# Top-32 attention: the search starts on the first half of the keys, the last contexts go to other banks in another order, the first gather waits for one token list

## The chip, the cores and the metric

One core of a Trainium2 chip. The metric is the device time of one execution in microseconds, lower is better. Engines: PE (matrix multiply), DVE (vector), ACT (scalar), POOL (GpSimd), SP (which issues most of the transfers).

## The reference, cut to what matters

Two layers with an attention and a feed-forward block each, for 4 batches of 512 tokens of width 256 and 1601 context rows. The change touches two places. The second layer's cross attention keeps, for each of 4 heads and each token, only the 32 largest of 1601 scores:

```
Q = (x_text @ Wq).reshape(Bb, Tt, H, DH)
K = (x_vision @ Wk).reshape(Bb, Gg, H, DH)
scores = jnp.einsum('bthd,bghd->bhtg', Q, K) / np.sqrt(DH).astype(np.float32)
scores = jnp.where(vision_mask[:, None, None, :], scores, -jnp.inf)
topv, topi = jax.lax.top_k(scores, K_TOP)
probs = jax.nn.softmax(topv, axis=-1)
attn = jnp.zeros_like(scores).at[bi, hi, ti, topi].set(probs)
attn_mean = attn.mean(axis=1)
V = x_vision @ Wv
c_t = jnp.einsum('btg,bgd->btd', attn_mean, V)
```

`c_t` then scales and shifts what goes through a long convolution and a feed-forward block. The other place is the first layer's feed-forward block, where each token goes to 2 of 8 experts; the kernel gathers the tokens of an expert in blocks of 128.

## The kernel before

Each engine has a program of its own, with waits and semaphores written out by hand; an engine runs its program in order. After a setup and the first layer's attention come the expert blocks, and then four batches one after the other, each with the top-32 attention, the convolution, the feed-forward block and a second attention.

**Expert blocks.** SP loads 39 token lists in order (L665), counted by `tokens_first` (the first 4) and `tokens_rest`. POOL gathers the rows of block i (L803). It waits for `tokens_first` ahead of block 0 and for `tokens_rest`, all the other 35 lists, ahead of block 4. PE turns a block (L1478) and runs its matmuls.

**Top-32 attention.** A batch has 4 tiles of 128 tokens and 4 heads, so 16 pairs of tile and head, numbered n and called heads here. PE makes the scores in steps m (`scores`, L1575 and L1578): a step holds two heads and one half of the keys, 0 to 799 or 800 to 1600, in banks 0 to 3 of the matmul memory. ACT copies each step to the score buffer (`score_out`, L1072) and counts `s1_ready`; step m + 1 goes into the same banks and waits for this copy. The first four steps stand among the 13 value matmuls of the batch (L1537), whose results ACT copies too (L1099), in the order of the program: the fourth score copy comes behind all 13 value copies.

DVE then finds the 32 largest in two stages. `search(n, k)` takes the eight largest of each part of 60 keys (L2370, 27 parts); `k` runs over 7 steps that hold parts 0 to 2, 3 to 6, 7 to 10, 11 to 14 and so on. The selection takes the 32 largest of the 216 candidates in 7 steps (L2385, L2387). The search of head n + 1 is interleaved with the selection of head n, step by step. Head 0's search stands alone ahead of the loop.

Behind the selection, ACT makes the exponentials (L1109) and, for even heads, marks the kept keys and counts them (L1114); for odd heads DVE marks and counts (L2409). PE sums the count over the tokens (`count`, L1589), ACT copies it (L1120, `count_ready`), and DVE's `settle(n)` waits for it, loads it into a register and branches on it, before `weight(n)` (L2356, L2358). In an even head n, `settle(n - 1)` and `weight(n - 1)` stand inside the selection, ahead of step 4's search; in an odd one behind its marks. In PE's program `count(n)` stands behind `scores(n + 4)`. POOL applies marks (L856) and sums heads (L848), for the last two heads DVE does (L2420, L2422, `p1_added`).

When a tile's four heads are summed, PE turns the mean probabilities (`turn_probs`, L1599: 13 chunks of keys, in banks 4 to 7), ACT copies them in four groups (`attn_turned`, L883 and L879, `aT_ready`), PE multiplies them with the values (`context`, L1607; each of two halves of the width sums over 13 chunks, 26 matmuls, in bank 4), and ACT copies the result (`context_out`, L1076, `ctx_ready`). Turning the next tile waits for that copy, as bank 4 is used again. Behind the last tile's contexts come `film` (L1647) and the rest of the batch, and SP's loads for it.

Of the kernel before, what the change touches and what calls it, by code (L numbers as in the profile page):

```python
# [12 lines left out]
ACT = mybir.ActivationFunctionType  # L13
AX = mybir.AxisListType

P = 128
NBATCH, SEQ, DIM = 4, 512, 256
QUARTER = 32
TILES = SEQ // P
DCH = DIM // P  # L20
GKEYS, DCTX = 1601, 192
CTXCH = 2
KCH = (GKEYS + P - 1) // P
KW = [min(P, GKEYS - P * k) for k in range(KCH)]
# [13 lines left out]
H1, D1, TOPK = 4, 32, 32  # L38
# [3 lines left out]
STEPS = [((0, 400), (400, 400)), ((800, 401), (1201, 400))]  # L42
PART = 60
PARTS = [(c, min(PART, GKEYS - c)) for c in range(0, GKEYS, PART)]
MASKED = 3.0e38

NSTATE = 64
# [25 lines left out]
def program(nc, a, dbg=None):  # L73
    ctx = ExitStack()
    with ctx:
# [10 lines left out]
        def nth(b, s, n):  # L86

            return per_batch[s.num] * b + n
# [43 lines left out]
        tokens = sb("tokens", [P, BLOCKS, 2])  # L132
# [34 lines left out]
        ps = ctx.enter_context(nc.psum_tensor("ps", [P, 8, 512], F32))  # L167
# [86 lines left out]
        attnT = at(o, [KCH, P]); o += KCH * P  # L254
        v1 = at(o, [KCH, DIM]); o += KCH * DIM
# [11 lines left out]
        c_tT = at(ARENA - 1024, [DCH, SEQ])  # L267
# [80 lines left out]
        taken_rows = nc.dram_tensor("taken_rows", [SLOTS, 2], F32).ap()  # L348
# [16 lines left out]
        def once(name):  # L365
            return early.enter_context(nc.semaphore(name))
# [17 lines left out]
        batch_ended = once("batch_ended")  # L384
        stored = once("stored")
        blocks_ready = once("blocks_ready")
        tokens_first = once("tokens_first")
        tokens_rest = once("tokens_rest")
        w_loaded = once("w_loaded")
# [71 lines left out]
        s1_ready = sem("s1_ready", 16)  # L461
# [14 lines left out]
        aT_ready = sem("aT_ready", 16)  # L476
        ctx_half = sem("ctx_half", 8)
        mask_loaded = sem("mask_loaded", 16)
        mask_ready = sem("mask_ready", 1)
        ctx_ready = sem("ctx_ready", 4)  # L480
# [53 lines left out]
        def _(sp):  # L534
# [127 lines left out]
            sp.wait_ge(scattered, nth(NBATCH - 1, scattered, 128))  # L662
            for i in range(BLOCKS):
                row = sp.value_load(rows_of[0:1, i:i + 1], min_val=0, max_val=SLOTS - P)
                sp.dma_start(tokens[:, i, :], taken_rows[bass.ds(row, P), :]).then_inc(tokens_first if i < 4 else tokens_rest, 16)  # L665
            for i in range(BLOCKS):
                sp.wait_ge(y_ready, i + 1)
                sp.dma_start(y_rows[i * P:(i + 1) * P, :], y_out[:, i % 2, :]).then_inc(y_stored[i % 2], 16)
# [72 lines left out]
        def _(pool):  # L741
# [53 lines left out]
            pool.wait_ge(xs_spilled, 16 * NBATCH)  # L795
            for i in range(BLOCKS):
                if i == 0:
                    pool.wait_ge(tokens_first, 16 * 4)
                if i == 4:
                    pool.wait_ge(tokens_rest, 16 * (BLOCKS - 4))  # L800
                if i >= 4:
                    pool.wait_ge(xb_turned, i - 3)
                G.indirect_dma_start(xb[:, i % 4, :], None, x_rows,  # L803
                                     bass.IndirectOffsetOnAxis(ap=tokens[:, i, 0:1].bitcast(I32), axis=0)).then_inc(gathered[i % 4], 16)
# [82 lines left out]
        def _(act):  # L887
            A = nc.scalar.activation
# [28 lines left out]
            with act.Fori(0, NBATCH) as b:  # L917
# [8 lines left out]
                for g in range(DCH):  # L926
                    A(q_f[:, g, :], ps[:, 6 + g, :], ACT.Identity, bias=bq0[:, g:g + 1], scale=D0 ** -0.5)
                    ins = A(q_p[:, 0, g, :], ps[:, 6 + g, :], ACT.Identity, bias=bq0[:, g:g + 1], scale=D0 ** -0.5)
                ins.then_inc(in_q_read, 1)
                n = 0  # L930
# [130 lines left out]
            for b in range(NBATCH):  # L1061
# [11 lines left out]

                def context_out(t):
                    act.wait_ge(ctx_half, nth(b, ctx_half, DCH * (t + 1)))
                    A(c_tT[:, :, t * P:(t + 1) * P], ps[:, 4, 0:DCH * P].rearrange("p (c q) -> p c q", q=P), ACT.Copy).then_inc(ctx_ready, 1)  # L1076

                def probs_used(n):

# [95 lines left out]
        def _(pe):  # L1175
# [20 lines left out]
            with pe.Fori(0, NBATCH) as b:  # L1196
# [7 lines left out]
                n = 0  # L1204
# [357 lines left out]
            for b in range(NBATCH):  # L1562
# [29 lines left out]
                def turn_probs(t, chunks):  # L1592

                    pe.wait_ge(p1_added, nth(b, p1_added, (H1 - 1) * (t + 1)))
                    if t >= 1:
                        pe.wait_ge(aT_ready, nth(b, aT_ready, 4 * t))
                        pe.wait_ge(ctx_ready, nth(b, ctx_ready, t))
                    for k in chunks:
                        ins = tr(ps[0:KW[k], 4 + k // 4, (k % 4) * P:(k % 4 + 1) * P], p_mean[:, t % 2, k * P:k * P + KW[k]], ident[:, :])  # L1599
                        if k % 4 == 3 or k == KCH - 1:  # L1600
                            ins.then_inc(aT_done, 1)

                def context(t, c):

                    pe.wait_ge(aT_ready, nth(b, aT_ready, 4 * t + 4))
                    for k in range(KCH):
                        ins = mm(ps[:, 4, c * P:(c + 1) * P], v1[0:KW[k], k, c * P:(c + 1) * P], attnT[0:KW[k], k, :],  # L1607
                                 start=(k == 0), stop=(k == KCH - 1))
                    ins.then_inc(ctx_half, 1)

# [20 lines left out]
                context(TILES - 2, 1)  # L1631
                pe.wait_ge(count_ready, nth(b, count_ready, TILES * H1))
                turn_probs(TILES - 1, range(KCH))
                for c in range(DCH):
                    context(TILES - 1, c)


                pe.wait_ge(ctx_ready, nth(b, ctx_ready, TILES))
# [143 lines left out]
        def _(dve):  # L1782
# [538 lines left out]
            for b in range(NBATCH):  # L2321
# [41 lines left out]
                def search(n, k):  # L2363

                    if n < NH:
                        if k == 0:
                            dve.wait_ge(s1_ready, nth(b, s1_ready, n // 2 * 2 + 2))
                        for j in range(len(PARTS) * k // steps_of, len(PARTS) * (k + 1) // steps_of):
                            c0, w = PARTS[j]
                            ins = V.max(cand[:, n % 2, 8 * j:8 * j + 8], s_sb[:, n % 6, c0:c0 + w])  # L2370
                        if k == steps_of - 1:
                            ins.then_inc(cand_ready, 1)
# [258 lines left out]
```

## Time and profile before

| | |
|---|---|
| median of 3 runs | 2830.28 us (2820.78 to 2838.3) |
| profiled execution, its time | 2834.18 us |
| its span, from first to last instruction | 2832.3 us |
| busy in the span | PE 81%, DVE 52%, ACT 52%, POOL 32% |
| chain that ended last | PE 45%, DVE 22%, POOL 11%, issue 9%, ACT 6%, DMA 4% |
| one batch's search and contexts, from the first score copy to the last context copy, first batch | 1155.6 to 1304.6 us |

Times in the rows are microseconds from the start of the span. A line number is one of the kernel before. A row of the timeline gives start, duration, engine, line, operation, output and inputs, how many instructions were merged, and in brackets the idle time ahead of it with the instruction that ended it. The releaser is inferred; "issue" is said where none was found. Register loads, branches and waits are not counted as work.

### The profile page before, as it was taken

The page shows a single profiled execution, that of the slowest core. Times are in us where ns is not written, and L with a number is a line of the kernel's source. Part 1 is how long each engine was busy: PE and PEld are TensorE (multiplying, and loading weights), DVE is VectorE, ACT ScalarE, POOL GpSimd, SP SyncE. Part 2 cuts the span into 40 slices and gives each one's busy share as a digit, 9 for nine tenths or more (in the row PEclk, how much of TensorE's full clock was granted, in tenths as well). Part 3 has the DMA queues.
Part 4 walks back from the last instruction along what each step waited for, and adds up shares of the span by engine and source line. Part 5 has one row for each costly group of instructions (what it writes and reads, how often), then busy time and mean ns, then how long its engine had stood idle before and what let it go on. Part 6 is the DMA issues. An engine that isn't in the chain of part 4 may idle for free.

```text
span 2832.3 us, 36690 instructions
## 1 busy us (share of the span) xinstructions
PE 2282.7 (81%) x12668; PEld 1294.6 (46%) x12668; DVE 1464.3 (52%) x4386; ACT 1459.8 (52%) x2268; POOL 916.9 (32%) x473
## 2 busy tenths in 40 slices
PE   0566999999965999768898668998668999678897
PEld 0423132323223665446555446556346556356565
DVE  8865012121231121696565696564795564894663
ACT  2243877777841222582266671375681366671374
POOL 2122001010101111372086471095471094460193
PEclk9988999999977999768999769999769999669998
DMA  1145743534151112103024103023103023103022
GB/s 57 45 156 167 124 66 62 90 47 61 53 209 27 45 47 69 45 1 123 0 43 52 46 1 123 1 46 49 45 1 123 1 51 47 36 1 115 0 31 45
DMA packets 176518, 166.53 MB, mean 59 GB/s; under 512 B 84049, under 2 KB 147153, under 8 KB 176305
## 3 DMA queue, kind: packets, MB, share of 16 engines
q1 hardware_dynamic: 168816, 154.73, 23.3%
q0 software_dynamic: 7504, 9.35, 1.8%
q8 instruction: 103, 1.69, 0.3%
q14 instruction: 95, 0.77, 0.1%
HBM read 131.88 MB, written 32.32 MB: 58 GB/s over the span
## 4 chain that ended last, share of the span: by engine, by line
PE 45%; DVE 22%; POOL 11%; issue 9%; ACT 6%; DMA 4%; SPq 2%; another core or an unknown queue 1%; DVEq 1%; POOLq 0%; ACTq 0%
DVE sb_xnT L2370 5%; PE ps L1314 5%; POOL sb_arena L735 5%; PE ps L1325 5%; POOL sb_xtn L733 4%; ACT sb_arena L966 3%; PE ps L1607 2%; PE ps L1496 2%; PE ps L1676 2%; PE ps L1728 2%; PE ps L1515 2%; PE ps L1509 2%; PE ps L1746 2%; PE ps L1656 2%; PE ps L1665 2%
## 5 line engine op out<-in xcount | busy, mean ns | idle before, releaser
L966 ACT ACTIVATE sb_arena<-ps 128x1024 f32<-128x1024 f32 x416 | 402.9, 1021 | 116.3 <-PE ps L1314 113.3
L2370 DVE MAX8 sb_xnT<-sb_arena 128x8 f32<-128x60 f32 (+1 forms) x1728 | 246.7, 205 | 33.1 <-ACT sb_arena L1072 33.1
L2531 DVE TENSOR_REDUCE sb_arena<-ps 128x2 f32<-128x1024 f32 x128 | 156.2, 1223 | 202.1 <-PE ps L1746 201.9
L1314 PE MATMUL ps<-sb_arena 96*128 96x512 bf16 x832 | 235.0, 388 | 23.7 <-ACT sb_arena L966 11.1
L1575 PE MATMUL ps<-sb_arena,sb_xnT 32*128 32x400 f32 (+1 forms) x512 | 161.6, 717 | 111.5 <-ACT sb_arena L1072 107.6
L856 POOL TENSOR_TENSOR sb_arena<-sb_arena 128x1601 f32<-128x1601 f32 x56 | 176.3, 3148 | 164.4 <-DVE sb_arena L2358 160.9
L1325 PE MATMUL ps<-sb_arena 128*32 128x512 f32 x1664 | 225.1, 613 | 1.4 <-ACT sb_arena L966 1.4
L735 POOL TENSOR_TENSOR sb_arena<-sb_arena,sb_xtn 128x1024 f32<-128x1024 f32 (+1 forms) x112 | 208.8, 1865 | 8.8
L791 POOL DMA_INDIRECT taken_rows<-sb_taken,sb_slots x32 | 31.2, 976 | 547.1 <-DVEq L2123 538.6
L1157 ACT ACTIVATE sb_arena<-ps 128x512 f32<-128x512 f32 x256 | 151.9, 593 | 89.5 <-PE ps L1714 89.1
L733 POOL TENSOR_TENSOR sb_arena<-sb_arena 128x1024 f32<-128x1024 f32 (+1 forms) x16 | 24.1, 1507 | 534.0 <-DVEq L2488 528.7
L1163 ACT ACTIVATE sb_arena<-ps,sb_arena 128x512 f32<-128x512 f32 x256 | 176.2, 689 | 28.9 <-DVE sb_arena L2531 20.2
L733 POOL TENSOR_TENSOR sb_xtn<-sb_arena 128x1024 f32<-128x1024 f32 (+1 forms) x112 | 175.6, 1568 | 8.8
L1314 PEld LDWEIGHTS ps<-sb_arena 96*128 96x128 bf16 x832 | 57.9, 98 | 232.3 <-ACT sb_arena L966 203.0
L1714 PEld LDWEIGHTS ps<-sb_ident,sb_arena 128*128 128x128 f32 x1024 | 111.1, 142 | 112.6 <-issue 65.7
L1714 PE MATMUL ps<-sb_ident,sb_arena 128*128 128x128 f32 x1024 | 145.7, 283 | 10.6 <-ACT sb_arena L1163 10.3
L1728 PE MATMUL ps<-sb_arena 128*64 128x128 f32 x2048 | 141.2, 281 | 14.9 <-POOLq L869 14.9
L1746 PE MATMUL ps<-sb_arena 64*128 64x512 f32 x512 | 147.0, 654 | 2.7 <-ACT sb_arena L1149 2.7
L992 ACT ACTIVATE sb_ln_std<-sb_ln_mv,sb_eps 128x1 f32<-128x1 f32 x48 | 14.1, 294 | 236.0 <-DVE sb_ln_mv L2030 212.1
L1027 ACT ACTIVATE sb_arena<-ps 128x512 f32<-128x512 f32 x39 | 23.3, 598 | 218.0 <-PE ps L1509 218.0
L848 POOL TENSOR_TENSOR sb_arena<-sb_arena 128x1601 f32<-128x1601 f32 x40 | 129.6, 3241 | 8.7 <-ACT sb_arena L1092 8.7
L1607 PE MATMUL ps<-sb_arena 128*128 128x128 f32 (+1 forms) x832 | 127.1, 324 | 3.6 <-ACT sb_arena L879 3.6
(350 smaller groups left out, 4552.9 us busy)
## 6 DMA issues: line engine op xcount, KB each, us to landing
sb_arena<-k_spill SPq DMA_DIRECT2D x96, 208.0 KB, 7.9
sb_arena<-in_ctxT SPq DMA_DIRECT2D x12, 1601.0 KB, 7.4
sb_arena<-in_dft SPq DMA_DIRECT2D x5, 2048.0 KB, 7.5
k_spill<-sb_arena SPq DMA_DIRECT2D x12, 832.0 KB, 5.2
sb_arena<-in_w SPq DMA_DIRECT2D x16, 512.0 KB, 7.3
sb_arena<-in_idft SPq DMA_DIRECT2D x4, 2048.0 KB, 8.6
sb_arena<-in_wf SPq DMA_DIRECT2D x8, 1024.0 KB, 11.9
o_rows<-sb_arena SPq DMA_DIRECT2D x32, 256.0 KB, 2.3
```

The source lines that it names most:

```text
L733: link(eng.tensor_tensor(heads(tmp[:, :, 0:nh * D2] if e else v2[:, :, hs]), src, mix, ALU.mult))
L735: link(eng.tensor_tensor(v2[:, :, hs], v2[:, :, hs], tmp[:, :, 0:nh * D2], ALU.add))
L856: G.tensor_tensor(e, e, kept01[:, n % 2, 0:GKEYS], ALU.mult).then_inc(p1_kept, 1)
L966: A(probs0[:, 2 * (m % 4):2 * (m % 4) + 2, :], ps[:, 2 * (m % 2):2 * (m % 2) + 2, :], ACT.Exp).then_inc(pair_probs, 1)
L1163: A(p2[:, n % 4, :], ps[:, S2_BANKS[n % 4], :], ACT.Exp, bias=nmax2[:, t, h:h + 1], accum_out=sums2[:, t, h:h + 1]).then_inc(p2_ready, 1)
L1314: ins = mm(ps[:, 2 * (m % 2) + i, :], k_stack[0:NSPLIT, h, k * P:(k + 1) * P], q_stack[0:NSPLIT, h, :], start=True, stop=True)
L1325: ins = mm(ps[32 * j:32 * j + 32, 4 + q % 2, :], v0s[b % 2][:, k, h * V0W:(h + 1) * V0W], probs0[:, (4 * g + j) % 8, :], start=(k == 0), s ...
L1607: ins = mm(ps[:, 4, c * P:(c + 1) * P], v1[0:KW[k], k, c * P:(c + 1) * P], attnT[0:KW[k], k, :], start=(k == 0), stop=(k == KCH - 1))
L1714: ins = tr(ps[:, 2 + n % 2, j * P:(j + 1) * P], p2[:, n % 4, j * P:(j + 1) * P], ident[:, :])
L1728: ins = mm(ps[j * D2:(j + 1) * D2, 4 + pair % 2, t * P:(t + 1) * P], v2[:, k, h * D2:(h + 1) * D2], pT2[:, (2 * s + j) % 4, k * P:(k + 1) ...
L1746: mm(ps[:, S2_BANKS[n % 4], :], q2[half, pair, t * P:(t + 1) * P], kT2[half, pair, :], start=True, stop=True).then_inc(s2_done, 1)
L2370: ins = V.max(cand[:, n % 2, 8 * j:8 * j + 8], s_sb[:, n % 6, c0:c0 + w])
```

## The change

Three edits, independent of each other.

1. `search` no longer waits for both halves of a pair's scores ahead of step 0. It waits for the first half ahead of part 0 and for the second ahead of part 13, the first part that reaches past key 800.
2. The contexts of the last two tiles leave bank 4: those of tile 2 go to bank 0, those of tile 3 to banks 1 and 2, one for each half of the width. The turn of the last tile no longer waits for the copy of tile 2's contexts. The last tile's contexts run over the chunks in the outer loop and the halves in the inner one, and wait for each group of four chunks by itself. The contexts of tile 2 wait for the last score copy, which reads bank 0.
3. The first token list has a semaphore of its own, `tokens_zero`. The first gather waits for it alone, the second for the other three of the first four.

```diff
+SECOND_HALF = min(j for j, (c, w) in enumerate(PARTS) if c + w > STEPS[1][0][0])
...
-                sp.dma_start(tokens[:, i, :], taken_rows[bass.ds(row, P), :]).then_inc(tokens_first if i < 4 else tokens_rest, 16)
+                sp.dma_start(tokens[:, i, :], taken_rows[bass.ds(row, P), :]).then_inc(tokens_zero if i == 0 else tokens_first if i < 4 else tokens_rest, 16)
...
                 if i == 0:
-                    pool.wait_ge(tokens_first, 16 * 4)
+                    pool.wait_ge(tokens_zero, 16)
+                if i == 1:
+                    pool.wait_ge(tokens_first, 16 * 3)
                 if i == 4:
                     pool.wait_ge(tokens_rest, 16 * (BLOCKS - 4))
...
                 def context_out(t):
                     act.wait_ge(ctx_half, nth(b, ctx_half, DCH * (t + 1)))
-                    A(c_tT[:, :, t * P:(t + 1) * P], ps[:, 4, 0:DCH * P].rearrange("p (c q) -> p c q", q=P), ACT.Copy).then_inc(ctx_ready, 1)
+                    src = ps[:, 4 if t < TILES - 2 else 0, 0:DCH * P].rearrange("p (c q) -> p c q", q=P)
+                    A(c_tT[:, :, t * P:(t + 1) * P], ps[:, 1:1 + DCH, 0:P] if t == TILES - 1 else src, ACT.Copy).then_inc(ctx_ready, 1)
...
                         pe.wait_ge(aT_ready, nth(b, aT_ready, 4 * t))
-                        pe.wait_ge(ctx_ready, nth(b, ctx_ready, t))
+                        pe.wait_ge(ctx_ready, nth(b, ctx_ready, min(t, TILES - 2)))
...
                     pe.wait_ge(aT_ready, nth(b, aT_ready, 4 * t + 4))
+                    if t == TILES - 2:
+                        pe.wait_ge(s1_ready, nth(b, s1_ready, TILES * H1))
                     for k in range(KCH):
-                        ins = mm(ps[:, 4, c * P:(c + 1) * P], v1[0:KW[k], k, c * P:(c + 1) * P], attnT[0:KW[k], k, :],
+                        ins = mm(ps[:, 4 if t < TILES - 2 else 0, c * P:(c + 1) * P], v1[0:KW[k], k, c * P:(c + 1) * P], attnT[0:KW[k], k, :],
                                  start=(k == 0), stop=(k == KCH - 1))
...
                 turn_probs(TILES - 1, range(KCH))
-                for c in range(DCH):
-                    context(TILES - 1, c)
+                for k in range(KCH):
+                    if k % 4 == 0:
+                        pe.wait_ge(aT_ready, nth(b, aT_ready, 4 * (TILES - 1) + k // 4 + 1))
+                    for c in range(DCH):
+                        ins = mm(ps[:, 1 + c, 0:P], v1[0:KW[k], k, c * P:(c + 1) * P], attnT[0:KW[k], k, :],
+                                 start=(k == 0), stop=(k == KCH - 1))
+                        if k == KCH - 1:
+                            ins.then_inc(ctx_half, 1)
...
                     if n < NH:
-                        if k == 0:
-                            dve.wait_ge(s1_ready, nth(b, s1_ready, n // 2 * 2 + 2))
                         for j in range(len(PARTS) * k // steps_of, len(PARTS) * (k + 1) // steps_of):
                             c0, w = PARTS[j]
+                            if j in (0, SECOND_HALF):
+                                dve.wait_ge(s1_ready, nth(b, s1_ready, n // 2 * 2 + (1 if j == 0 else 2)))
                             ins = V.max(cand[:, n % 2, 8 * j:8 * j + 8], s_sb[:, n % 6, c0:c0 + w])
```

## Rows read from the trace of the kernel before

**Rows 1.** The page's costliest groups, DVE's search.

```profile
L2370 DVE MAX8 sb_xnT<-sb_arena 128x8 f32<-128x60 f32 (+1 forms) x1728 | 246.7, 205 | 33.1 <-ACT sb_arena L1072 33.1
```

**Rows 2.** The timeline, start of the first batch's search.

```profile
1155.62 1.50 ACT L1072 ACTIVATE sb_arena<-ps 128x1600 f32<-128x1600 f32 x1 [3.61 <-PE ps L1578]
...
1162.66 3.38 DVE L2370 MAX8 sb_xnT<-sb_arena 128x8 f32<-128x60 f32 x27 [6.07 <-ACT sb_arena L1072]
...
1164.86 1.50 ACT L1072 ACTIVATE sb_arena<-ps 128x1600 f32<-128x1600 f32 x1 [1.51 <-PE ps L1578]
...
1175.20 1.49 ACT L1072 ACTIVATE sb_arena<-ps 128x1604 f32<-128x1604 f32 x1
...
1176.72 0.47 DVE L2370 MAX8 sb_xnT<-sb_arena 128x8 f32<-128x60 f32 x3 [4.18 <-ACT sb_arena L1072]
...
1179.07 0.57 DVE L2370 MAX8 sb_xnT<-sb_arena 128x8 f32<-128x60 f32 x4
```

**Rows 3.** The timeline, first batch, from the fifth score copy to head 1's weight.

```profile
1181.59 1.50 ACT L1072 ACTIVATE sb_arena<-ps 128x1600 f32<-128x1600 f32 x1
...
1183.15 1.71 PE L1575 MATMUL ps<-sb_arena,sb_xnT 32*128 32x401 f32 x4 [1.66 <-ACT sb_arena L1072]
...
1186.79 0.19 PE L1589 MATMUL ps<-sb_ones,sb_arena 128*1 128x1 f32 x2
...
1187.02 0.16 ACT L1120 ACTIVATE sb_arena<-ps 1x1 f32<-1x1 f32 x1 [2.10 <-PE ps L1589]
...
1188.03 0.16 DVE L2356 RECIPROCAL sb_arena<-sb_arena 128x1 f32<-128x1 f32 x1 [0.46 <-issue]
```

**Rows 4.** The timeline, last batch, head 1's weight.

```profile
2443.07 0.16 DVE L2356 RECIPROCAL sb_arena<-sb_arena 128x1 f32<-128x1 f32 x1 [0.46 <-issue]
```

**Rows 5.** The chain in order of time (start, us, what), DVE in the first batch.

```profile
1220.29 0.38 DVE sb_arena L2385
...
1221.38 0.49 DVE sb_xnT L2370 x4
1221.87 0.29 DVE sb_arena L2385
```

**Rows 6.** The timeline, odd heads' weights without idle time, first and last of eight.

```profile
1261.66 0.16 DVE L2356 RECIPROCAL sb_arena<-sb_arena 128x1 f32<-128x1 f32 x1
...
2530.36 0.16 DVE L2356 RECIPROCAL sb_arena<-sb_arena 128x1 f32<-128x1 f32 x1
```

**Rows 7.** The timeline, end of the first batch's top-32 attention.

```profile
1293.06 1.89 DVE L2422 SCALAR_TENSOR_TENSOR sb_arena<-sb_arena 128x1601 f32<-128x1601 f32 x1
...
1295.07 0.38 ACT L1076 ACTIVATE sb_arena<-ps 128x256 f32<-128x256 f32 x1 [7.11 <-PE ps L1607]
...
1295.60 1.61 PE L1599 MATMUL ps<-sb_ident,sb_arena 128*128 128x128 f32 x13 [0.56 <-ACT sb_arena L1076]
1296.32 1.57 ACT L883 ACTIVATE sb_arena<-ps 128x512 f32<-128x512 f32 x3 [0.87 <-PE ps L1599]
...
1298.10 6.07 PE L1607 MATMUL ps<-sb_arena 128*128 128x128 f32 x52 [0.89 <-ACT sb_arena L879]
```

**Rows 8.** Windows, contexts alone (L1607): stretch, us, busy (count), granted clock, DMA.

```profile
core 0: us, PE busy (x) PEld busy (x), PEclk, DMA share, GB/s
1286.27:1295.03 8.76, 8.76 (x52) 8.57 (x52) 0.68 0.21 30
...
1298.10:1304.20 6.10, 6.07 (x52) 5.88 (x52) 1.00 0.02 4
```

**Rows 9.** The timeline, last tile's turn in the second and fourth batches.

```profile
1710.07 1.89 DVE L2422 SCALAR_TENSOR_TENSOR sb_arena<-sb_arena 128x1601 f32<-128x1601 f32 x1
...
1712.33 1.61 PE L1599 MATMUL ps<-sb_ident,sb_arena 128*128 128x128 f32 x13 [0.57 <-ACT sb_arena L1076]
...
2549.49 1.61 PE L1599 MATMUL ps<-sb_ident,sb_arena 128*128 128x128 f32 x13 [0.85 <-DVE sb_arena L2422]
```

**Rows 10.** The timeline, expert block 4: its gather and PE's turn of it.

```profile
903.15 0.95 POOL L803 DMA_INDIRECT sb_arena<-x_rows,sb_tokens  x1 [33.54 <-DMA sb_tokens<-taken_rows]
...
905.87 0.69 PE L1478 MATMUL ps<-sb_ident,sb_arena 128*128 128x128 f32 x2 [14.61 <-DMA sb_arena<-x_rows,sb_tokens]
```

More of the change, by code:

```diff
@@ L386, in program @@
         blocks_ready = once("blocks_ready")
+        tokens_zero = once("tokens_zero")
         tokens_first = once("tokens_first")
```

## The prediction, made before the change was run

> **What bounds the kernel now.** I read the page first, for which groups of instructions wait and on whom; then the timeline of one batch at the three places that the change touches; then the chain in order of time, to see whether the waits found there are on it. The page gives the group that the first edit is about: the 1728 small maximum searches on DVE (L2370) sat idle for 33.1 us, all of it for the score copies of ACT (L1072) [rows 1]. The timeline splits this: two waits a batch, in the first batch 6.07 us ahead of the very first search and 4.18 us ahead of the search of head 2 [rows 2]. A reader would now subtract them. What decides is the next thing that DVE waits for, and this is behind the two: in each batch the second weight (L2356, the one of head 1) starts after an idle time that the profile calls "issue", 0.46 us in the first batch and 0.46 in the last [rows 3, 4]. "Issue" is what is left when no releaser was found. The code names one: settle(1) waits for count_ready, then reads a register and branches, which are not counted as work. And ACT's copy of that count (L1120) starts 1.01 us ahead of the weight [rows 3]. So in the first part of a batch DVE follows ACT and PE, not the other way round.
>
> **The change part by part.**
>
> Search on the first half. Before, head 0's search needs both copies; now parts 0 to 12 need the first alone and part 13 (keys 780 to 839) waits for the second. DVE is free at 1162.66 - 6.07 = 1156.59, the first copy ends at 1155.62 + 1.50 = 1157.12, and 27 parts take 3.38 us, 0.125 each [rows 2]. So 13 parts, 1.63 us, go ahead of the wait. Head 2's search, interleaved with head 1's selection, waits likewise: its first half was copied from 1164.86 on, the second only at 1175.20 to 1176.69 [rows 2]. That copy does not move: ACT does it after the thirteen value copies that PE paces. DVE resumes at 1176.72 now, and step 3 of the search, whose third part is number 13, starts at 1179.07 [rows 2]; 1179.07 + 2 x 0.125 - 1176.72 = 2.6 us of work move ahead of this wait (it takes in the 1.63). If DVE kept that lead to the end of the stage it would be 4 x 2.6 = 10.4 us.
>
> It can't keep it. What is late next is the count of head 1. ACT copies score step 4 at 1181.59, which ends at 1183.09, and nothing ahead of it on ACT waits for DVE once the fourth copy is done; PE starts the following scores at 1183.15, released by that copy; the count of head 1 stands behind these scores in PE's queue and starts at 1186.79, ACT copies it at 1187.02, and DVE's weight starts at 1188.03 [rows 3]. DVE's own contribution to the count was long there. So the weight of head 1 stays at 1188.03 and the 0.46 in front of it, with the wait for head 0's count ahead of it, grows by up to 2.6. From there everything is as before. Gain: nothing, with both ends kept for the range: 0 and 10.4.
>
> The added wait. Each of 64 heads gets one more wait on DVE, in front of part 13, nearly always met already. Queued behind it are the rest of the search and the selection. The nearest row is the same wait in its old place: a 216-wide maximum ahead of it takes 0.38 until the next starts, the same maximum without it 0.29 [rows 5], so 0.09. From below: behind four parts there is also a wait (for a step of the selection), and four take 0.49, about 0.12 each [rows 5], no more than the 0.125 above; so 0. Where DVE waits at the weight anyway the cost is covered by that wait (0.46); the cover is gone in the pairs of heads whose odd weight shows no idle time. I count eight such pairs over the four batches (first and last of them in [rows 6]), 16 heads: 16 x 0.09 = 1.4 us. I take 1.4, as the wait itself is the nearest row; 0 and 64 x 0.09 = 5.8 are the ends.
>
> The Trainium skill (VectorE: DVE Perf Modes, section "The DRAIN you can't avoid") reports a chain of eight copies that took the same time with a semaphore after each and with one at the end: a semaphore costs nothing there. The rows above differ by 0.09 at one place; by the rule this term would be 0 and the sum 1.4 us lower.
>
> The last contexts. Now: the contexts of tile 2 run on PE as 52 matmuls; ACT copies them at 1295.07 (0.38); only then, at 1295.60, PE turns the last tile's probabilities (13 transposes, 1.61), as they go to the same bank [rows 7]. With bank 0 for these contexts, the turn waits for PE itself (52 matmuls end at 1295.03 [rows 8]) and for DVE's last sum (1293.06 + 1.89 = 1294.95 [rows 7]): start at about 1295.10, 0.50 earlier. Second: the last 52 context matmuls wait for all four copies of the turned probabilities, and start at 1298.10, 2.50 after the turn [rows 7]. In the new order four chunks suffice. The first copy starts 0.72 after the turn (1296.32) and three take 1.57 [rows 7], so the first is there some 1.3 after it; the turn itself ends 1.61 after it. PE comes free last: start at about 1.65 instead of 2.50, 0.85 earlier. The copies come every half microsecond, a group of 16 matmuls takes 16/52 x 6.07 = 1.9 us [rows 8], so PE never waits again. The number of matmuls and weight loads is the same; the wait for the last score copy, added ahead of tile 2's contexts, was met long before, since the scores run three heads ahead. In the first batch that is 1.35 us. In the second the sum ends at 1710.07 + 1.89 = 1711.96 and the turn starts at 1712.33: with a tenth for the handing-over some 0.28 earlier now, and 0.28 + 0.85 = 1.13. In the fourth DVE's sum already is the releaser (0.85 us of idle put down to L2422) [rows 9]: only 0.85. The third is as the first. Sum 1.35 + 1.13 + 1.35 + 0.85 = 4.7 us. What follows (film, transforms, the loads that SP issues when the contexts are done) hangs on these contexts and moves with them. From below: 0 if PE turns out slower at changing banks; from above 4 x 1.35 = 5.4.
>
> The first gather. It starts three token lists earlier. But the fifth gather waits for all 39 lists until 903.15, and PE sat idle 14.61 us in front of block 4 for it [rows 10]. The lists are issued in the same order, so block 4 starts when it did; the earlier blocks lengthen that gap. Gain 0.
>
> **The sum.** 0 - 4.7 + 1.4 + 0 = -3.3 us. On the profiled execution's 2834.2 us (its span of 2832.3 and 1.9 around it) that gives 2830.9; that execution is 3.9 above the median of the three runs, 2830.3. I predict for the median: 2830.3 - 3.3 = 2827. The three runs spread over 18 us, and 1% is 28 us, about what a measurement of this kernel can tell from no change.
>
> **The rivals.**
>
> DVE's lead stays. For it: the chain that the profile draws runs mostly through DVE in this stage, and eight pairs show no wait at the weight [rows 6]. Against: the pinned weight in every batch [rows 3, 4]. Time: 2830.3 - 10.4 - 4.7 + 1.4 = 2816.6, about 2817. Chance 0.15.
>
> The other side: the last contexts lose the full clock. The same 52 matmuls took 8.76 us at a granted clock of 0.68 and 6.07 at 1.00 [rows 8]. Should the new order, changing its output bank every few matmuls and stopping at four waits, run at the lower level, it costs 2.7 a batch, 10.8 in all: -3.3 + 10.8 = +7.5, 2838. It decides from 0.8 us a batch on. Against: PE's pauses get shorter, not longer. Chance 0.08.
>
> The added wait is on the path for all heads: -4.7 + 5.8 = +1.1, 2831. Against: DVE has idle time in most pairs. Chance 0.10.
>
> The change moves nothing that can be seen: the first and third edits for the reasons above, the second because PE pays at the bank change what it saves. 2830.3 + 1.4 for the wait is 2832. Chance 0.08.
>
> **How the numbers follow.** The forecast has 0.53, the four rivals 0.41, and 0.06 is for what I have not thought of. The range for 8 in 10 runs from 2814 (the kept lead, and some of the spread of the runs) to 2838 (the lost clock); the likeliest case alone spans 2822 to 2832. No case reaches 1% on either side, so within 1% has 0.94, and the unforeseen is shared, 0.03 on each side.
>
> **What would show it.** Right: the idle time of L2370 for L1072 falls from 33.1 to some 22 us and that of L2356 rises by about as much; the second L2356 of the first batch still starts 32.4 us after its first L1072 (1155.62 to 1188.03); the turn of the last tile starts right behind the contexts of tile 2, and the last contexts 1.6 to 1.7 us behind the turn, 6.1 long; PE's gap ahead of block 4 grows by a microsecond or so and ends as late after the scatter as before. Wrong: the second L2356 moves to 30 us behind that copy (the lead is kept); the last contexts take over 7 us (the clock); the spacing of weights without idle time grows by more than 0.2 us a pair (the waits).

## The result, and the profile after

The changed kernel takes 2823.22 us (median of 12 executions, 2816.4 to 2834.83), the kernel before 2831.78 in 12 executions beside it: a ratio of 0.9971, 95% interval 0.9957 to 0.9984, so 8.2 us less (4.5 to 12.2). The forecast was 2827, 3.3 less. The profiled execution spans 2823.1 us where that of before spans 2832.3. Cut at the same instructions, the 9.2 us between the two fall like this (four batches together):

| stretch | before | after | difference |
|---|---|---|---|
| start to the first score copy of batch 1 | 1155.62 | 1158.77 | +3.15 |
| first to fourth score copy | 72.64 | 71.00 | -1.64 |
| fourth score copy to the second weight (head 1) | 51.73 | 51.73 | 0.00 |
| second weight to the last weight | 410.92 | 410.40 | -0.52 |
| last weight to the film product | 54.68 | 48.85 | -5.83 |
| film product to the next batch's first copy, or the end | 1086.75 | 1082.35 | -4.40 |

Only the fifth line is the work of an edit. In the second line all of the 1.64 lies in batch 1, whose first scores ran partly at the lower clock before (granted clock 0.92 in this stretch, 1.00 after); in the last line the change touches nothing, and the 128 matmuls of the hidden layer in it took 63.1 us before and 59.4 after.

**The search.** The group of small maxima on the page, and the weights' reciprocal in the groups by line (busy, mean ns, idle time ahead of it and what ended most of it):

```profile
L2383 DVE MAX8 sb_xnT<-sb_arena 128x8 f32<-128x60 f32 (+1 forms) x1728 | 247.6, 206 | 19.2 <-ACT sb_arena L1076 19.2
L2369 DVE RECIPROCAL sb_arena<-sb_arena 128x1 f32<-128x1 f32 x64 | 10.4, 162 | 27.8 <-issue 15.2 <-ACT sb_arena L1125 11.7
```

The search now waits for 19.2 us in place of 33.1 [rows 1]. The weights, which idled 18.5 us before, idle 27.8: of 13.9 us saved, 9.3 are waited away there. Batch by batch it closes: in batches 2 to 4 the search waits 2.59 us less each, and the first two weights 2.48 more each. In batch 1 the weights too wait 2.49 more, but the search 6.08 less: DVE, free from 1156.59 on before [rows 2], was busy there with other work until 1161.49, so some 3.5 us of the shorter wait were never saved. The timeline of batch 1 behind the fourth copy (start, duration, idle time ahead in brackets; answers to [rows 2, 3]):

```profile
1176.73 1.49 ACT L1076 ACTIVATE sb_arena<-ps 128x1604 f32<-128x1604 f32 x1
1178.24 1.28 ACT L1114 ACT_TABLE_LOAD   x1
1178.26 0.34 DVE L2383 MAX8 sb_xnT<-sb_arena 128x8 f32<-128x60 f32 x2 [3.25 <-ACT sb_arena L1076]
...
1182.73 0.08 DVE L2422 DVE_READ_ACCUMULATOR sb_arena<-sb_arena 128x1 f32 x1
1183.06 0.16 ACT L1125 ACTIVATE sb_arena<-ps 1x1 f32<-1x1 f32 x1
...
1184.44 0.16 DVE L2369 RECIPROCAL sb_arena<-sb_arena 128x1 f32<-128x1 f32 x1 [1.63 <-issue]
1184.68 1.71 PE L1580 MATMUL ps<-sb_arena,sb_xnT 32*128 32x401 f32 x4 [1.66 <-ACT sb_arena L1076]
...
1188.32 0.19 PE L1594 MATMUL ps<-sb_ones,sb_arena 128*1 128x1 f32 x2
1188.55 0.16 ACT L1125 ACTIVATE sb_arena<-ps 1x1 f32<-1x1 f32 x1 [2.10 <-PE ps L1594]
1189.57 0.16 DVE L2369 RECIPROCAL sb_arena<-sb_arena 128x1 f32<-128x1 f32 x1 [1.31 <-ACT sb_arena L1125]
```

DVE's own work ahead of the first weight, which ends with the read of head 1's count, starts that read 6.00 us behind the start of the fourth copy. DVE then stands still for 1.63, until head 0's count, which ACT copied at 1183.06, has been read; at the second weight it stands for 1.31 more, where it stood 0.46 [rows 3], and the weight comes 12.84 us behind the copy. Before it was 12.83.

**The contexts.** PE, ACT and DVE at the end of batch 1's attention (answers to [rows 7, 8]), then PE's windows of the two groups of contexts (length, busy, granted clock), and last the film product of batch 1 before:

```profile
1287.71 8.71 PE L1614 MATMUL ps<-sb_arena 128*128 128x128 f32 x52
1294.49 1.89 DVE L2435 SCALAR_TENSOR_TENSOR sb_arena<-sb_arena 128x1601 f32<-128x1601 f32 x1
1296.48 1.61 PE L1604 MATMUL ps<-sb_ident,sb_arena 128*128 128x128 f32 x13
1297.21 1.57 ACT L887 ACTIVATE sb_arena<-ps 128x512 f32<-128x512 f32 x3 [0.37 <-PE ps L1604]
1297.93 6.00 PE L1645 MATMUL ps<-sb_arena 128*128 128x128 f32 x52
1304.40 1.12 PE L1660 MATMUL ps<-sb_arena 128*128 128x512 f32 x2 [0.47 <-ACT sb_arena L1081]
```

```profile
1287.71:1296.42 8.71, 8.71 (x54) 0.68 0.22 32
1297.93:1303.93 6.00, 6.00 (x54) 1.00 0.17 25
```

```profile
1304.65 7.13 PE L1647 MATMUL ps<-sb_arena 128*128 128x512 f32 x16 [0.47 <-ACT sb_arena L1076]
```

From the start of DVE's last sum to the film product it is 9.91, 9.91, 9.90 and 9.91 us in the four batches; before it was 11.59, 11.31, 11.53 and 11.03. The turn (L1604) now starts 1.98 to 1.99 behind that sum in every batch, and the contexts 1.45 behind the turn.

**The first gather.** POOL's gathers, SP's lists and PE's start on block 4 (answers to [rows 10]):

```profile
863.77 42.90 SPq L667 DMA_DIRECT2D sb_tokens<-taken_rows  x39
866.27 0.98 POOL L807 DMA_INDIRECT sb_arena<-x_rows,sb_tokens  x1 [9.41 <-DMA sb_tokens<-taken_rows]
869.62 0.96 POOL L807 DMA_INDIRECT sb_arena<-x_rows,sb_tokens  x1 [2.36 <-DMA sb_tokens<-taken_rows]
...
908.28 0.95 POOL L807 DMA_INDIRECT sb_arena<-x_rows,sb_tokens  x1 [35.18 <-DMA sb_tokens<-taken_rows]
911.07 0.69 PE L1483 MATMUL ps<-sb_ident,sb_arena 128*128 128x128 f32 x2 [18.35 <-DMA sb_arena<-x_rows,sb_tokens]
```

The first gather comes 2.50 us after the first list in place of 6.19, and the fifth 44.51 us after it, as before to the hundredth. PE's gap ahead of block 4 took up what was won: 18.35 us in place of 14.61.

### The profile page after: what moved, and what is told of

It reads as the page before. It is cut to its first block, busy times and chain, and to the rows that moved or that the text cites. A ratio compares the mean times of both kernels' runs of the same rounds, so it can differ in the third digit from the quotient of the medians.

```text
span 2823.1 us, 36698 instructions
## 1 busy us (share of the span) xinstructions
PE 2273.0 (81%) x12668; PEld 1290.0 (46%) x12668; DVE 1465.2 (52%) x4386; ACT 1458.7 (52%) x2268; POOL 916.9 (32%) x473
## 4 chain that ended last, share of the span: by engine, by line
PE 46%; DVE 21%; POOL 11%; ACT 7%; issue 7%; DMA 5%; SPq 2%; DVEq 1%; POOLq 0%; ACTq 0%
POOL sb_arena L737 5%; PE ps L1319 5%; PE ps L1330 5%; DVE sb_xnT L2383 4%; POOL sb_xtn L735 4%; ACT sb_arena L970 3%; PE ps L1501 2%; PE ps L1741 2%; PE ps L1520 2%; PE ps L1514 2%; PE ps L1689 2%; PE ps L1759 2%; PE ps L1669 2%; PE ps L1678 2%; PE ps L1660 2%
## 5 line engine op out<-in xcount | busy, mean ns | idle before, releaser
L2383 DVE MAX8 sb_xnT<-sb_arena 128x8 f32<-128x60 f32 (+1 forms) x1728 | 247.6, 206 | 19.2 <-ACT sb_arena L1076 19.2
L1168 ACT ACTIVATE sb_arena<-ps,sb_arena 128x512 f32<-128x512 f32 x256 | 176.1, 688 | 28.8 <-DVE sb_arena L2544 20.1
L1741 PEld LDWEIGHTS ps<-sb_arena 128*64 128x64 f32 x2048 | 111.0, 138 | 36.1 <-issue 18.1
```

The costliest lines, as they stand in the source:

```text
L1168: A(p2[:, n % 4, :], ps[:, S2_BANKS[n % 4], :], ACT.Exp, bias=nmax2[:, t, h:h + 1], accum_out=sums2[:, t, h:h + 1]).then_inc(p2_ready, 1)
L1741: ins = mm(ps[j * D2:(j + 1) * D2, 4 + pair % 2, t * P:(t + 1) * P], v2[:, k, h * D2:(h + 1) * D2], pT2[:, (2 * s + j) % 4, k * P:(k + 1) ...
```

## Experiments

All times are medians. The ratios are to the kernel before, run on the same chip in between; it took 2831.77, 2830.06 and 2830.27 us in the three groups of runs (e1 to e4, e5 to e8, e9 to e12). An execution's time goes loosely with its mean granted clock: the twelve of the changed kernel run from 2816.4 us at 0.898 to 2834.83 at 0.891. Edits of a few us are therefore read from the stretches of the traces, which repeat to 0.02 us wherever the clock is the same.

### One edit at a time (e1, e2, e3)

The kernel before with one of the three edits each:

```diff
 # e1: the search
-if k == 0:
-    dve.wait_ge(s1_ready, nth(b, s1_ready, n // 2 * 2 + 2))
...
+if j in (0, SECOND_HALF):
+    dve.wait_ge(s1_ready, nth(b, s1_ready, n // 2 * 2 + (1 if j == 0 else 2)))
 # e2: the contexts
-pe.wait_ge(ctx_ready, nth(b, ctx_ready, t))
+pe.wait_ge(ctx_ready, nth(b, ctx_ready, min(t, TILES - 2)))
...
 # e3: the first gather
-pool.wait_ge(tokens_first, 16 * 4)
+pool.wait_ge(tokens_zero, 16)
...
```

> The kernel before with the first edit alone: the search waits for the first half, then ahead of part 13 for the second. Theory (the count of head 1 is pinned behind the scores in PE's queue): the time stays at that of before, a difference of 0 within 2 us; the weight of head 1 stays 12.8 to 13.2 us behind the fourth score copy in every batch, the idle time of the search falls by some 11 to 14 us and that of the weights rises by 9 to 10. Rival (the lead is kept, in part at least): faster by up to 10.4 us, and the weight of head 1 comes earlier after the fourth copy. If the added wait costs 0.09 in the eight pairs without idle time, it is 1.4 us slower.

> The kernel before with the second edit alone: other banks and chunk groups for the last two tiles' contexts. Theory: the whole gain of the change is here, 5.8 us by the four batches of the profile after (1.7, 1.4, 1.6, 1.1 from the last head's weight to the film), so a ratio near 0.998. Rival (the first edit pays the rest of the measured 8.2): this one gives 5.8 and stays clearly short of the whole change. If PE paid at the bank change, less than 2.

> The kernel before with the third edit alone: the first gather waits for one token list. Theory: 0 within 2 us; the first gather starts 3.3 us earlier behind the first list's issue, the fifth as late behind it as before (44.5 us), PE's idle time ahead of block 4 grows from 14.6 to about 16. Rival (the start of the blocks counts): 3.3 us faster.

Search alone: 2831.81 us, 1.0002 (0.9985 to 1.0019). Contexts alone: 2821.25, 0.9965 (0.995 to 0.998). Gather alone: 2831.04, 0.9989 (0.9976 to 1.0002). The contexts are the whole gain that can be measured (5.7 to 14.2 us by the interval, 5.8 in the trace of the whole change). In e1 the fourth copy to the second weight takes 12.84, 13.21, 12.85 and 12.83 us, as before and after (12.83, 13.21, 12.85, 12.84 and 12.84, 13.21, 12.84, 12.84).

### Which half of the contexts' edit (e9, e10)

```diff
 # e9: tile 2's contexts in bank 0; the last ones in bank 4 and behind all four copies, as before
-ps[:, 4, c * P:(c + 1) * P]
+ps[:, 0 if t == TILES - 2 else 4, c * P:(c + 1) * P]
...
 # e10: tile 2's contexts in bank 4, so the turn waits for their copy; the last ones by chunk groups
-for c in range(DCH):
-    context(TILES - 1, c)
+for k in range(KCH):
+    if k % 4 == 0:
+        pe.wait_ge(aT_ready, nth(b, aT_ready, 4 * (TILES - 1) + k // 4 + 1))
+    for c in range(DCH):
+        ins = mm(ps[:, 1 + c, 0:P], ...)
...
```

> The kernel before with one half of the second edit: tile 2's contexts in bank 0, so that the turn of the last tile need not wait for their copy; the last contexts wait for all four copies as before. Theory (the 5.8 us that the two traces show between DVE's last sum and the film product fall into 1.3 for the bank, 4.2 for the chunk groups and 0.3 for a faster hand-over): the turn starts 1.98 us after the start of DVE's last sum in every batch, in place of 2.54, 2.26, 2.48, 1.98; the last contexts still 2.50 behind the turn; together 1.3 us, 2829 on a before of 2830. Rival (the early start of the contexts comes from the free bank and not from the order): the contexts start 1.45 behind the turn here too, 5.5 us.

> The kernel before with the other half: the last contexts by chunk groups in banks 1 and 2, tile 2's contexts in bank 4 as before, so that the turn waits for their copy. Theory: the turn starts 2.54, 2.26, 2.48, 1.98 us after the start of DVE's last sum as before, the last contexts 1.45 behind the turn in place of 2.50 and end at the film product 0.07 sooner: 4 x 1.12 = 4.5 us, 2825 to 2826. Rival (as for the bank): contexts 2.50 behind the turn, 0 to 0.3 us.

2829.06 us, 0.9999 (0.9984 to 1.0013), and 2830.57, 0.9993 (0.9981 to 1.0006): the times don't resolve either half, and e10's median lies some 5 us above the expected 2825 to 2826, though the expected 4.5 us are inside its interval. The timelines do. PE in batch 1, e9 first (its last sum on DVE starts at 1289.91), then e10 (last sum at 1294.55):

```profile
1291.90 1.61 PE L1600 MATMUL ps<-sb_ident,sb_arena 128*128 128x128 f32 x13 [0.15 <-issue]
1294.40 6.07 PE L1610 MATMUL ps<-sb_arena 128*128 128x128 f32 x52 [0.89 <-ACT sb_arena L879]
1300.94 1.55 PE L1650 MATMUL ps<-sb_arena 128*128 128x512 f32 x3 [0.47 <-ACT sb_arena L1077]
```

```profile
1296.99 1.61 PE L1600 MATMUL ps<-sb_ident,sb_arena 128*128 128x128 f32 x13 [0.56 <-ACT sb_arena L1077]
1298.44 6.00 PE L1641 MATMUL ps<-sb_arena 128*128 128x128 f32 x52
1304.91 1.55 PE L1656 MATMUL ps<-sb_arena 128*128 128x512 f32 x3 [0.47 <-ACT sb_arena L1077]
```

The free bank moves the turn to 1.99 us behind the last sum and leaves the contexts at 2.50 behind the turn; the chunk groups leave the turn behind the copy, at 2.44, and bring the contexts to 1.45. Last sum to film product over the batches: 11.03, 11.04, 11.04, 11.03 in e9 and 10.36, 9.91, 10.36, 10.19 in e10, against 11.59, 11.31, 11.53, 11.03 before: 1.3 us for the bank and 4.6 for the groups, of which 4 x 1.12 = 4.5 lie behind the start of the turn (9.05 us from the turn to the film product before, 7.92 in e10). In the traces the theory stands and the rivals fall.

### What pins the second weight (e4, e5, e6)

e4 is the changed kernel with PE's count of five heads a batch ahead of the next scores:

```diff
+count_first = n % H1 == 1 or n == 3
+if count_first:
+    count(n)
 if n + 4 < TILES * H1:
     scores(n + 4)
...
-count(n)
+if not count_first:
+    count(n)
```

> The whole change, and in PE's program the count of the odd heads 1, 3, 5, 9 and 13 stands ahead of the scores that it stood behind. Takes away what pins the weight of head 1 by the theory. Theory: the weight of head 1 moves up by 2 to 3 us against the fourth score copy, since DVE's lead of 2.6 us is no longer waited away, and pairs of heads take 14.25 instead of 14.6 where they were pinned: 2.6 x 4 = 10 us and some 6 more against the change, ratio near 0.991 to 0.994 of before. Rival (ACT or POOL is the limit there, the count only looked late): the same time as the change, or slower, because scores now start 0.8 us later.

e5 is e4 with the search's edit undone, e6 is e4 with the table load moved:

```diff
 # e6, on ACT, in the loop that copies the values
 A(v1[0:KW[k], k, :], ps[0:KW[k], 6 + n % 2, 0:DIM], ACT.Copy).then_inc(c_ready, 1)
+if k == 5:
+    A(top_e[:, 1, 0:1], eps[:, 0:1], ACT.Exp)
```

> The count ahead of the scores, as in e4, but the search waits for both halves of a head's scores as before the change (its edit undone). What e4 left open: of the lead that the first edit gives, only 1.2 to 1.6 us a batch came out at the second weight, since DVE still waits for the fourth score copy and has little left to do behind it. Theory (the first edit is worth what DVE does ahead of that copy, once the count is out of the way): the second weight comes 12.8 us after the fourth copy again in place of 11.6, so 4 x 1.2 to 1.6 = 5 to 6 us slower than e4, about 2825. Rival (e4's gain comes from the moved count alone, the first edit gives nothing even then): the second weight at 11.6 us, the time within 1 us of e4, about 2820.

> e4 and one more edit: a one-element exponential on ACT behind the sixth value copy, where ACT sat idle for 2.57 us, so that the table load of 1.28 us no longer stands between the fourth score copy and head 0's exponential. Theory (behind the fourth copy ACT's own chain, copy, table load, exponential, sign, count, sets the first weight): the first weight, which idled 1.27 us for ACT's copy of the count, moves up by 1.1 to 1.3 us and the second weight with it, 4 x 1.2 = about 5 us faster than e4, about 2815. Rival (DVE's own search sets it): DVE has some work left that fills the gap, both weights stay within 0.3 us, the time within 1 us of e4, 2819 to 2820.

e4: 2819.53 us, 0.995 (0.9931 to 0.9969). e5: 2825.72, 0.9974 (0.9962 to 0.9985). e6: 2813.88, 0.9944 (0.993 to 0.9957). Start of the fourth copy to the first and to the second weight, batch by batch:

| kernel | to the first weight | to the second weight |
|---|---|---|
| before | 8.58, 8.58, 8.58, 8.58 | 12.83, 13.21, 12.85, 12.84 |
| after | 7.71, 7.36, 7.36, 7.70 | 12.84, 13.21, 12.84, 12.84 |
| e4 | 7.71, 7.36, 7.36, 7.70 | 11.61, 11.64, 11.27, 11.60 |
| e5 | 8.58, 8.58, 8.58, 8.58 | 12.48, 12.85, 12.49, 12.48 |
| e6 | 6.28, 6.48, 6.00, 6.27 | 10.18, 10.75, 9.91, 10.17 |

With the count out of PE's queue behind the scores, the second weight moves up, which the search's edit alone had not done. So the count was the pin. But the gain stays well below the whole lead of 10.4, and the expectation of e4 was too high: by the medians e4 is only some 4 us faster than the changed kernel, and the two intervals overlap. Its profiled execution is 7.6 us shorter: 5.6 at the second weights, 5.2 between them and the last ones (405.24 against 410.40; four of the five moved counts of a batch stand here), 0.6 ahead of the first score copy, and 3.8 are given back behind the film product, where nothing was changed. The first weight hasn't moved. There a second pin (something else that holds it in its place) stands, which the weights' rows of e4 in batch 2 name, and e6 in batch 1 shows without it:

```profile
1596.06 0.16 DVE L2373 RECIPROCAL sb_arena<-sb_arena 128x1 f32<-128x1 f32 x1 [1.28 <-ACT sb_arena L1125]
1600.34 0.16 DVE L2373 RECIPROCAL sb_arena<-sb_arena 128x1 f32<-128x1 f32 x1 [0.47 <-issue]
```

```profile
1162.79 1.28 ACT L1106 ACT_TABLE_LOAD   x1
1170.80 1.49 ACT L1076 ACTIVATE sb_arena<-ps 128x1604 f32<-128x1604 f32 x1
1172.18 1.62 ACT L1116 ACTIVATE sb_arena<-sb_arena 128x1601 f32<-128x1601 f32 x1
...
1177.08 0.16 DVE L2375 RECIPROCAL sb_arena<-sb_arena 128x1 f32<-128x1 f32 x1 [0.20 <-issue]
1180.98 0.16 DVE L2375 RECIPROCAL sb_arena<-sb_arena 128x1 f32<-128x1 f32 x1
```

Behind the fourth copy ACT does table load, exponential, sign and the copy of head 0's count one after the other, and DVE waits for the end of it. Taking 1.28 us of table load out of this chain moves both weights up by 0.9 to 1.4 us a batch. The first weight then comes at 6.00 to 6.48 us, close behind the end of DVE's own marks (6.08), so it could hardly have moved further. The Trainium skill ("ScalarE: Activation LUTs", section "What ACT_TABLE_LOAD costs") puts a switch of tables at 2.66 us, the load and a drain. The load took 1.28 us here, and head 0's exponential on ACT started 2.81 us behind the start of the fourth copy with it (e4) and 1.39 without (e6), in all four batches: 1.42 for the switch, so no drain of its own shows on top of the load, and here the measured figure counts.

e5 against e4: with the count moved, undoing the search's edit costs 0.87, 1.21, 1.22 and 0.88 us at the second weight, 4.2 in all. So the edit is worth 4.2 us there, not nothing, as the rival had it, and a little less than the 5 to 6 forecast, because the moved count alone gives 0.35 a batch.

### The price of a wait that is met (e7)

```diff
 c0, w = PARTS[j]
-if j in (0, SECOND_HALF):
-    dve.wait_ge(s1_ready, nth(b, s1_ready, n // 2 * 2 + (1 if j == 0 else 2)))
+dve.wait_ge(s1_ready, nth(b, s1_ready, n // 2 * 2 + (1 if j < SECOND_HALF else 2)))
```

> The changed kernel with a wait that is already met ahead of each of the 27 parts of a head's search, 25 more a head, 1600 in all. Theory of the prediction (a met wait costs DVE 0.09 us): a pair of heads without idle time grows by 50 x 0.09 = 4.5 us; over the 16 heads without cover 25 x 16 x 0.09 = 36 us, over all 64 heads 144 us: 2859 to 2967. Rival (a met wait costs nothing, the 0.09 was the difference between two groups of other lengths): pairs stay at 14.25 us, the time that of the changed kernel, 2823 within 4.

2823.51 us, 0.9982 (0.9968 to 0.9996). The maxima in the groups by line:

```profile
L2382 DVE MAX8 sb_xnT<-sb_arena 128x8 f32<-128x60 f32 (+1 forms) x1728 | 247.2, 205 | 19.2 <-ACT sb_arena L1076 19.2
```

Pairs of heads without idle time take 14.24 to 14.26 us with 50 waits more, as they do in the kernels before and after (14.24 to 14.27); the second weight to the last one takes 409.56 us against 410.40. So 1600 waits that are already met cost nothing that shows.

### The lists (e8, e12)

e8 is the changed kernel with the token lists issued in nine groups and each gather waiting for its own group; e12 is e8 with the third edit undone.

```diff
-for i in range(BLOCKS):
-    ...   # all 39 lists, then the blocks' outputs
+for g in range(len(LIST_ENDS)):      # 4, 8, 14, 18, ... BLOCKS
+    if g >= 2:
+        sp.wait_ge(tokens_rest, 16 * (LIST_ENDS[g - 1] - 4))
+    for i in range(LIST_ENDS[g - 1] if g else 0, LIST_ENDS[g]):
+        token_list(i)
+    if g >= 2:
+        ...   # the output of block g - 2
-if i == 4:
-    pool.wait_ge(tokens_rest, 16 * (BLOCKS - 4))
+if i in LIST_ENDS:
+    pool.wait_ge(tokens_rest, 16 * (LIST_ENDS[LIST_ENDS.index(i) + 1] - 4))
```

> The changed kernel with the 39 token lists issued in nine groups (4, 4, 6, 4, 4, 4, 4, 4, 5), the block outputs issued between the groups, and each gather waiting for its own group. Theory (the fifth gather, which waits for all 39 lists, sets the block loop's start, so the third edit could not show): the fifth gather comes some 12 us after the first list in place of 44.5, PE goes from block 3 to block 4 without the gap of about 17 us, and the kernel is 12 to 16 us faster than the changed one, 2807 to 2811. Rival (what follows the gather stage, the scan or the loads, sets the end of the stage and hides the lists as well): the blocks end earlier but the next stage starts where it did, 2823 within 3.

> e8 with the third edit undone: the first gather waits for the first four token lists again. Theory (the third edit was hidden by the fifth gather's wait alone, and pays once that is gone): the first gather comes 3.3 us later and block 0 with it, and as PE then runs from block to block without a pause, the stage ends 2 to 3.5 us later, about 2807. Rival (block 0 and 1 have slack in their start): 2804.6 within 1.

e8: 2804.58 us, 0.9911 (0.9897 to 0.9925), more than forecast. e12: 2809.83, 0.9916 (0.9889 to 0.9943); these intervals overlap. The rows do not: SP's lists, the first gather and PE's first and last block, e8 and then e12:

```profile
861.07 16.49 SPq L668 DMA_DIRECT2D sb_tokens<-taken_rows  x14
863.57 0.99 POOL L816 DMA_INDIRECT sb_arena<-x_rows,sb_tokens  x1 [8.94 <-DMA sb_tokens<-taken_rows]
866.55 0.66 PE L1492 MATMUL ps<-sb_ident,sb_arena 128*128 128x128 f32 x2 [25.76 <-DMA sb_arena<-x_rows,sb_tokens]
871.25 0.95 POOL L816 DMA_INDIRECT sb_arena<-x_rows,sb_tokens  x1 [0.91 <-DMA sb_tokens<-taken_rows]
...
1087.84 0.38 PE L1492 MATMUL ps<-sb_ident,sb_arena 128*128 128x128 f32 x2
```

```profile
853.62 16.65 SPq L667 DMA_DIRECT2D sb_tokens<-taken_rows  x14
859.82 0.98 POOL L813 DMA_INDIRECT sb_arena<-x_rows,sb_tokens  x1 [12.29 <-DMA sb_tokens<-taken_rows]
862.85 0.66 PE L1489 MATMUL ps<-sb_ident,sb_arena 128*128 128x128 f32 x2 [29.21 <-DMA sb_arena<-x_rows,sb_tokens]
...
1084.06 0.38 PE L1489 MATMUL ps<-sb_ident,sb_arena 128*128 128x128 f32 x2
```

Counted from the first list, the fifth gather comes at 10.18 us in e8 in place of 44.51, and the last block starts at 226.77 in place of 246.85: 20.1 us earlier; the first score copy of batch 1 comes 274.8 us behind the first list in place of 295.0, so all of it reaches the batches. With the third edit undone the first block starts 3.75 us later (9.23 against 5.48) and the last one 3.67 (230.44 against 226.77): nothing hides it any more. The third edit had been hidden by the fifth gather's wait.

### All together (e11)

> The changed kernel with the token lists in groups (e8), the count of five heads ahead of the scores (e4) and the early table load (e6). Theory (the lists act ahead of the batches, the other two inside them, so they add): e8's 2804.6 less the 9 us that e6 gained over the changed kernel, about 2795; DVE being early leaves PE idle for 2.7 us ahead of the turn, as in every batch of e6, which gives back 1.6 us a batch and is in that number. Rival (they share a wait): 2800 or more.

2793.05 us, 0.9869 (0.9842 to 0.9897): 37 us under the kernel before, 30 under the changed one by the medians, from 4 executions. The edits add: in the traces the stretch ahead of the first score copy is e8's (1135.3 us against 1135.9), and the fourth copies to the second weights are e6's (41.0 both).

## Why the prediction came out as it did

**The search: 0, as forecast, and by the mechanism named.** DVE's lead was put at 2.6 us and its loss at the counts. DVE's own work for the first weight moved from 8.58 us behind the fourth copy, where it had no idle time, to 6.00 + 0.08; it waits 1.63 and 1.31 - 0.46 = 0.85 us longer, 2.5 in all. e4 shows that the second pin is PE's order. The upper end of 10.4 could not be had with one pin less: e4 has its second weights 5.6 us earlier over the four batches, e6, with both pins eased, 10.7. One sign had been chosen badly: the second weight of batch 1 was to stay 32.4 us behind the first score copy, and it came 30.80 behind it, near the 30 that were to mean a kept lead. What had shrunk was the stretch from the first to the fourth copy (19.58 to 17.96, its scores ran at a higher clock). The sign of some 22 us for the search's idle time was missed too (19.2), by the 3.5 us of batch 1 that were other work. In batches 2 to 4 the distance from the first copy to the second weight is 30.89, 30.52 and 30.52, before 30.89, 30.54 and 30.53.

**The contexts: -4.7 forecast, -5.8 in the trace.** The turn's share was sized right (0.50, 0.28, 0.50 and 0 forecast; 0.55, 0.27, 0.50 and 0 measured). The term that was mis-sized is the start of the last contexts: "PE comes free last: start at about 1.65 instead of 2.50". It was 1.45, 0.16 ahead of the end that the profile gives the turn; a matmul's end in the profile is modelled, and the forecast took it for the time at which PE comes free; 4 x 0.20 = 0.8. From their start to the film product it took 6.47 in place of 6.55, 0.3 more.

**The added wait: +1.4 forecast, 0 measured.** This term failed. The 0.09 us between two neighbouring maxima [rows 5] was taken for the price of a wait; 1600 such waits (e7) cost nothing. The other end, 0, held. By the Trainium skill ("VectorE: DVE Perf Modes", section "The DRAIN you can't avoid") a semaphore after each of eight copies costs nothing extra. e7 agrees.

**The gather: 0, as forecast**, for the reason given. Only the growth of the gap ahead of block 4 was "a microsecond or so" and is 3.7: the first gather comes 3.69 us earlier (three lists at 42.90 / 39 = 1.10 each are 3.3 of it), and all of it went into the gap, as block 4 starts 47.30 us behind the first list, before 47.23.

**The sum.** With these two terms mended it is 0 - 5.8 + 0 + 0 = -5.8, inside the measured -12.2 to -4.5; the -3.3 on record lies outside. That the median fell by 8.2 and not 5.8 isn't settled: 5.8 is within the interval, and in the two profiled executions the rest of their difference lies in stretches that no edit shortens and whose clock differs from one execution to the next. That 2827 lies as near as 3.8 us to the measured 2823.2 is partly luck: its base of 2830.3 was 1.5 us below the median of the twelve executions before.

**The rivals.** The time alone would not have told the forecast from the kept lead, as 2823.2 lies between 2827 and 2817. The runs do: the kept lead and the wait on the path are refuted (e1, e7), and that nothing moves is too (e2). The lost clock did not strike in the profiled execution of the changed kernel, but it exists, and not through the change of banks that was named; it is told below.

## What to carry to other kernels

A wait that is removed counts only up to the next thing that the engine waits for: follow the same engine to its next two waits and ask which queue they stand in; here PE's order hid 4.2 us of an edit, a table load on ACT stood in front of another 5, and one semaphore over 39 lists in front of 20. An edit that is worth nothing alone can pay once the pin behind it is gone (the third edit: 0 and then 3.7 us). For edits of a few us compare stretches between the same instructions of two traces, batch by batch, rather than medians of executions that lie 18 us apart.

## What the runs showed of the hardware

Where PE finished early, time was lost. In 15 of the 56 batches that were profiled, tile 2's contexts ran at the full clock (1.00, 2.4 GHz, to which it had risen 0.14 to 0.95 us before they began) and ended 0.72 us ahead of the start of DVE's last sum. PE then stood for 2.7 us, and 0.5 to 1.3 us behind the start of the turn the granted clock fell to the lower of the two levels, 1.2 GHz, for a part of the turn and of the last contexts. In the other 41 the clock rose only while tile 2's contexts ran, so they ended later; PE stood for at most 1.1 us, and the turn ran in its 1.61 us at 1.00. Batch 1 of e6, timeline and windows (contexts of tile 2, turn, last contexts):

```profile
1277.19 6.07 PE L1616 MATMUL ps<-sb_arena 128*128 128x128 f32 x52
1285.97 1.94 PE L1606 MATMUL ps<-sb_ident,sb_arena 128*128 128x128 f32 x13 [2.71 <-issue]
1287.70 7.32 PE L1651 MATMUL ps<-sb_arena 128*128 128x128 f32 x52
1295.49 1.99 PE L1666 MATMUL ps<-sb_arena 128*128 128x512 f32 x4 [0.47 <-ACT sb_arena L1081]
```

```profile
1277.19:1283.26 6.07, 6.07 (x54) 1.00 0.16 22
1285.97:1287.70 1.73, 1.73 (x13) 0.83 0.57 76
1287.70:1295.02 7.32, 7.32 (x53) 0.81 0.13 20
```

Last sum to film product is then 11.5 us in place of 9.9 with the chunk groups (e2 batch 4, e6 all four), and 13.7 in place of 11.0 to 11.6 with the old order (e1 and e3, batch 2). In e1 and e3 the contexts lie in bank 4 in the old order, so the clock is not lost to the changing of banks, as the rival had it. With the new order the loss was smaller, 1.6 us (13 batches) against 2.1 to 2.6 (two batches). That the pause brings the clock down fits all 56 batches, but it is not shown: no run lengthens the pause alone, and a pause does not always do it. In the trace of before PE stood for 3.12 us ahead of 1559.45, and the granted clock stayed at 1.00 from 1550 to 1566.
